# First expert stage with its output product turned to tokens by features, and the end of the first attention in another order

## The chip, the cores and the metric

The kernel runs on the 8 cores of one Trainium2 chip, one program on every core with 4 of the 32 batch items each. The time is the device time in microseconds (us) of the slowest core, the median of several executions. The cores don't exchange anything; the spans of the profiled execution lie within 0.5 us of each other, and all rows below are those of the slowest core.

## The reference, cut to what matters

x is 128 tokens by 128 features per batch item, the context 77 by 128. Four sublayers follow one another, each adds to x:

```
x += tanh(g_xattn[0]) * attention(norm(x), ctx)        # 16 heads of 8, rotary positions
x += tanh(g_ffn[0]) * norm(decode(...)) * ln_g + ln_b  # "spikes": see below
x += tanh(g_xattn[1]) * cross_attention(norm(x), ctx)  # one wide head, D = 128
x += tanh(g_ffn[1]) * moe(norm(x))                     # 4 of the experts per token, and a shared one
```

The second sublayer is the one whose expert stage changes:

```
c = sigmoid(norm(x) @ W_enc + b_enc) @ W_s2c + b_s2c   # 64 features per token
gates = softmax of the top 2 of 8 logits (c @ Wr + br), zero elsewhere
y = sum_e gates[:, e] * (relu(c @ W1[e] + b1[e]) @ W2[e] + b2[e])     # M = 64 in, 128 hidden, 64 out
decode(...) = sigmoid(y @ W_c2s + b_c2s) @ W_dec + b_dec
```

The kernel works the sigmoids out as hyperbolic tangents.

## The kernel before, in words

The 4 batch items form two groups of two (NB = 2, so GT = 256 tokens side by side). Every engine has one instruction stream, written out by hand in an order of its own; semaphores join them, and an instruction that waits holds all behind it on its engine. There is no scheduler.

**First attention.** 16 units u of four heads (QUADS = 4 units per item). For each: scores on TensorE, maximum and shift on VectorE (L931, L937), a transpose by TensorE, two exponentials on ScalarE (L684, L687: full width and 16-bit), their difference as a 16-bit second part on GpSimd (`second_part`, L595), and the weighted sum on TensorE (`weigh`). After the four units of an item `output_sum`, `output_inverse`, `output_divide`, `out_turn`, `out_project` and `residual0` (L945 to L961) finish it. Items 0 and 1 are group 0 and begin the second sublayer while items 2 and 3 are still in the attention.

**Second sublayer, per group g.** `front_norm`, `front_encode`, `front_tanh`, `front_input` give c; `front_high` (L718, L723) keeps it whole in `c` and in its high part in `cs`, and `front_input_low` (L976) adds the low part. `front_logits`, `vector_logits`, `vector_gates` and `scalar_exp` (L218 to L289, L238) work out the gates as tokens by experts (`router_d`) and split them for `front_gates` (L295), a transpose to experts by tokens, which ScalarE copies to `gt` (L300). Per expert n (0 to 7 of group 0, 8 to 15 of group 1) there are `hidden(n)` on TensorE (L1450, L1451), `relu(n)` on ScalarE (L733), `spread_gate0(n)` on TensorE (L1462: the gate of this expert spread over 128 partitions), `gated0(n)` on VectorE (L988: gate times hidden activation, `hp`), and `expert_out(n)` on TensorE (L1478, 256 columns, all experts summed in one bank of the matrix memory), ahead of them `expert_bias` (L1472, L1473). Then come `tail_high` (L740), `tail_low`, `tail_spikes`, `tail_tanh`, `tail_decode`, and the norm with `tail_centre` (L1002) and `tail_add` (L1011), which gives x to the second attention (`a_norm_`, `a_rows` L133, `a_turn` L139, `a_turned_rows` L144, `a_queries` L1515, `a_scores` L1524, `a_shift` L1028 and L1032, `a_exps` L774, `a_turn_weights` L1538, `a_attend` L1545, `a_residual` L1072).

**Last sublayer.** `b_norm_`, `b_rows`, `b_turn`, `b_high`, `b_low`, `b_logits` (L1555) and then 48 blocks `up(n)` (L305 to L307), n below 24 for group 0. Group 1 walks through its second sublayer's tail and its attention between them.

`keep_warm(bank, k)` is k products of nothing with 512 columns (L1322). The weights of the last sublayer come by DMA into a ring of 8 buffers; ScalarE rounds each piece to its high part (`piece_high_`, L695), and GpSimd makes the low part from both (`piece_low_`, L600). Pieces 0 to 2 are the small weights of the second sublayer, `small` (3) to `small + 7` those of the last one. An inverse square root of a norm is a power on GpSimd (`pool_inverse`, L125 and L128).

## Time and profile before

| | |
|---|---|
| median of 3 runs | 144.75 us (144.72 to 144.77) |
| time of the profiled execution | 143.34 us |
| its span, slowest core | 141.5 us (cores 141.0 to 141.5) |
| TensorE busy | 131.2 us, 93% of the span |
| VectorE, ScalarE, GpSimd busy | 102.5, 71.4, 57.7 us |
| granted TensorE clock | 1.0 on every core |

The profiled execution is one run of the program: its own time is 1.84 us above its span, and 1.41 us below the median of the timed runs. TensorE's busy share also holds the products of nothing, so 93% doesn't say that its useful work bounds the kernel. The order of the work, and what waits for what, stands in the chain and in the timelines.

### The profile page before, as it was taken

How to read it: one execution, taken by the hardware profiler on the slowest of the kernel's cores; microseconds unless marked ns; L12 is line 12 of the kernel's file. 1: busy time of each engine (PE TensorE's matmuls, PEld its weight loads, DVE VectorE, ACT ScalarE, POOL GpSimd, SP SyncE). 2: the span in 40 equal slices, each digit the busy share in tenths (PEclk: the TensorE clock that was granted, in tenths of full speed). 3: DMA queues.
4: the chain of work that ended last, by engine and by line, in shares of the span. 5: the costliest groups of instructions: out<-in, count | busy, mean ns of one | idle time of the engine just before them, and what ended most of it. 6: DMA issues, size and time to landing. Idle time of an engine off the chain costs nothing.

```text
span 141.5 us, 3063 instructions; the slowest of 8 cores (141.0 to 141.5 us)
## 1 busy us (share of the span) xinstructions
PE 131.2 (93%) x1012; PEld 111.8 (79%) x1012; DVE 102.5 (72%) x342; ACT 71.4 (50%) x167; POOL 57.7 (41%) x68
## 2 busy tenths in 40 slices
PE   6986999999798999898999999979999999999992
PEld 2364778878565887535798999979999999999991
DVE  0489999999428761594968798699869757766673
ACT  3053797699756695625854754333333433332330
POOL 8406689678798789722660166300200000000000
PEclk9999999999999999999999999999999999999999
DMA  4759897000008189100000000000000010000001
GB/s 123 170 127 251 246 297 267 0 0 7 0 0 201 37 255 293 61 0 2 5 0 0 0 0 5 0 0 5 0 5 0 5 37 0 0 2 5 0 0 37
DMA packets 4929, 8.64 MB, mean 61 GB/s; under 512 B 655, under 2 KB 2704, under 8 KB 4896
## 3 DMA queue, kind: packets, MB, share of 16 engines
q1 hardware_dynamic: 4834, 8.16, 20.7%
q0 software_dynamic: 80, 0.29, 0.7%
q8 instruction: 8, 0.13, 0.4%
q14 instruction: 7, 0.06, 0.2%
HBM read 8.19 MB, written 0.26 MB: 60 GB/s over the span
## 4 chain that ended last, share of the span: by engine, by line
PE 60%; DVE 17%; POOL 12%; issue 5%; ACT 3%; DVEq 0%; POOLq 0%; ACTq 0%
PE bank L1623 14%; PE bank L305 8%; PE bank L306 8%; PE bank L307 8%; PE bank L1322 4%; DVE a_mx L931 4%; POOL w1l L600 3%; POOL w2l L600 2%; PE bank L1478 2%; PE bank L1333 2%; DVE a_ss L937 2%; DVE a_qz L1151 2%; POOL l_sel L647 2%; POOL wsl L600 2%; POOL a_p L595 2%
## 5 line engine op out<-in xcount | busy, mean ns | idle before, releaser
L796 ACT ACTIVATE si<-bank 128x256 f32<-128x256 f32 x48 | 18.4, 384 | 32.4 <-PE bank L307 32.3
L1623 PE MATMUL bank<-l_w,gated 128*128 128x128 f32 x192 | 28.6, 274 | 0.0
L1103 DVE TENSOR_TENSOR gated<-bank,si 128x256 f32<-128x256 f32 x48 | 20.2, 420 | 6.8 <-ACT si L796 5.9
L1623 PEld LDWEIGHTS bank<-l_w,gated 128*128 128x128 f32 x192 | 25.1, 190 | 0.0
L595 POOL TENSOR_TENSOR a_p<-a_p 77x512 f16<-77x512 f32 x16 | 18.3, 1153 | 4.8 <-ACT a_p L687 3.7
L305 PE MATMUL bank<-xh,w1l 128*128 128x256 f32 x48 | 17.9, 373 | 0.0
L306 PE MATMUL bank<-xl,w1h 128*128 128x256 f32 x48 | 13.6, 282 | 0.0
L1322 PE MATMUL bank<-idle 128*128 128x512 bf16 x36 | 12.4, 462 | 1.2 <-DVE idle L1160 1.2
L307 PE MATMUL bank<-xh,w1h 128*128 128x256 f32 x48 | 13.5, 281 | 0.0
L307 PE MATMUL bank<-xh,w2h 128*128 128x256 f32 x48 | 13.4, 279 | 0.0
L306 PE MATMUL bank<-xl,w2h 128*128 128x256 f32 x48 | 13.3, 278 | 0.0
L305 PE MATMUL bank<-xh,w2l 128*128 128x256 f32 x48 | 13.3, 278 | 0.0
L1333 PE MATMUL bank<-a_kb,a_qz 128*128 128x308 f32 x32 | 11.7, 452 | 1.4 <-DVE a_qz L1151 1.1
L684 ACT ACTIVATE a_p<-bank 77x512 f32<-77x512 f32 x16 | 9.5, 592 | 3.7 <-PE bank L1344 2.5
L600 POOL TENSOR_TENSOR w1l<-ring,w1h 128x768 fp32r<-128x768 f32 x4 | 7.3, 1824 | 9.6 <-DVE router_parts L289 7.0
L1113 DVE TENSOR_TENSOR gated<-bank,gated 128x256 f32<-128x256 f32 x16 | 6.7, 420 | 5.0 <-PE bank L1602 5.0
L1130 DVE SCALAR_TENSOR_TENSOR x<-bank,l_gx,x 128x128 f32<-128x128 f32 x32 | 9.6, 342 | 0.9 <-PE bank L1623 0.5
L1344 PEld LDWEIGHTS bank<-const,a_ss 128*77 128x77 f32 x64 | 7.9, 147 | 2.7 <-DVE a_ss L937 0.5
L1344 PE MATMUL bank<-const,a_ss 128*77 128x128 f32 x64 | 9.7, 273 | 0.4 <-DVE a_ss L937 0.4
L687 ACT ACTIVATE a_p<-bank 77x512 f16<-77x512 f32 x16 | 9.4, 585 | 0.0
L1478 PE MATMUL bank<-gated,we 128*128 128x256 f32 x32 | 9.3, 384 | 0.0
L306 PEld LDWEIGHTS bank<-xl,w1h 128*128 128x128 f32 x48 | 9.2, 192 | 0.1
(213 smaller groups left out, 313.3 us busy)
## 6 DMA issues: line engine op xcount, KB each, us to landing
ring<-in_w SPq DMA_DIRECT2D x8, 384.0 KB, 9.1
l_w<-in_w SPq DMA_DIRECT2D x4, 384.0 KB, 7.5
wf<-in_wf SPq DMA_DIRECT2D x1, 526.5 KB, 5.0
ring<-in_ws SPq DMA_DIRECT2D x2, 256.0 KB, 6.4
we<-in_ws SPq DMA_DIRECT2D x1, 512.0 KB, 8.3
a_wa<-in_wa SPq DMA_DIRECT2D x3, 128.0 KB, 4.3
wl<-in_wl SPq DMA_DIRECT2D x1, 265.0 KB, 5.5
x<-in_x SPq DMA_DIRECT2D x1, 256.0 KB, 3.2
```

The lines of the kernel that those rows point to most:

```text
L305: nc.tensor.matmul(out, w_low, m_high, start=start, stop=False)
L306: nc.tensor.matmul(out, w_high, m_low, start=False, stop=False)
L307: return nc.tensor.matmul(out, w_high, m_high, start=False, stop=stop)
L595: nc.gpsimd.tensor_tensor(p2[:, u % 4, :], p32[:, u % 2, :], p1[:, u % 4, :], ALU.subtract)\
L600: nc.gpsimd.tensor_tensor(piece(low_of, i), came(i), piece(high_of, i).bitcast(F32), ALU.subtract)\
L796: nc.scalar.activation(si[:, n % 2, :], bank_h1[n % 2][:, 0:GT], ACT.Silu).then_inc(si_ready.sem, 1)
L1103: nc.vector.tensor_tensor(out, bank_h2[n % 2][:, 0:GT], si[:, n % 2, :], ALU.mult)\
L1322: nc.tensor.matmul(bank[:, :], idle[:, 0:128], idle[:, :], start=True, stop=True)
L1333: nc.tensor.matmul(bank_s[u % 2][:, 0:NQ * S].rearrange("t (j s) -> t j s", j=NQ), qz[:, c, b * T:(b + 1) * T], kb[:, :, b, :], start=True ...
L1344: last = nc.tensor.transpose(bank_t[u % 2][0:S, j * T:(j + 1) * T], ss[:, u % 3, j, :], ident)
L1478: nc.tensor.matmul(bank_y[:, 0:GT], we2[:, e * 2 * M0:(e + 1) * 2 * M0], hp[:, n % 3, :], start=False, stop=e == E0 - 1).then_inc(y_made.s ...
L1623: made = nc.tensor.matmul(sum_at(k, t), ag[:, n % 4, t * T:(t + 1) * T], w3[:, c * 128:(c + 1) * 128], start=first and (final or t == 0), ...
```

## The change

The output product of an expert is turned: the activation (128 hidden features by 128 tokens) is now the stationary side and the weight (64 columns) the moving one, so each expert gives tokens by features. A gate is then one number per partition, and VectorE scales and sums in one instruction per item (`add_expert`); the copies of gates over partitions (`spread_gate0`), the weights of that product and the memory for it are gone. The sum (128 tokens by 64 features, twice beside each other) is transposed back by TensorE in `expert_sum`, on top of the bias products.

```
-                def gated0(n):
-                    dve.wait_ge(r_ready.sem, n + 1)
-                    dve.wait_ge(g_made.sem, n + 1)
-                    if n >= 3:
-                        dve.wait_ge(y_made.sem, n - 2)
-                    nc.vector.tensor_tensor(hp[:, n % 3, :], bank_g[n % 2][:, 0:GT], r[:, n % 2, :], ALU.mult)\
-                        .then_inc(hp_ready.sem, 1)
+                def add_expert(n):
+                    g, e = divmod(n, E0)
+                    if e == 0:
+                        dve.wait_ge(router0.steps.sem, router0.steps.upto(g, 7))
+                    dve.wait_ge(y_made.sem, n + 1)
+                    for t in range(NB):
+                        made, gate = bank_e[n % 3][:, t * M0:(t + 1) * M0], router0.d[:, t, e:e + 1]
...
+                            dve.wait_ge(y_summed.sem, y_summed.upto(g, NB * (e - 1) + t + 1))
+                            last = nc.vector.scalar_tensor_tensor(out=out, in0=made, scalar=gate, in1=so_far,
+                                                                  op0=ALU.mult, op1=ALU.add)
+                        last.then_inc(y_summed.sem, 1)
...
-                def expert_out(n):
-                    g, e = divmod(n, E0)
-                    pe.wait_ge(hp_ready.sem, n + 1)
-                    nc.tensor.matmul(bank_y[:, 0:GT], we2[:, e * 2 * M0:(e + 1) * 2 * M0], hp[:, n % 3, :], start=False,
-                                     stop=e == E0 - 1).then_inc(y_made.sem, 1)
+                    pe.wait_ge(r_ready.sem, n + 1)
+                    for t in range(NB):
+                        last = nc.tensor.matmul(bank_e[n % 3][:, t * M0:(t + 1) * M0], r[:, n % 3, t * T:(t + 1) * T],
+                                                we2[:, e * 2 * M0:e * 2 * M0 + M0], start=True, stop=True)
+                    last.then_inc(y_made.sem, 1)
+
+                def expert_sum(g):
+
+                    pe.wait_ge(router0.ready.sem, g + 1)
...
+                    pe.wait_ge(y_summed.sem, y_summed.upto(g))
+                    for t in range(NB):
+                        last = nc.tensor.matmul(bank_y[:, t * T:(t + 1) * T], acc_twice[:, g, t, :], ident, start=False, stop=t == NB - 1,
+                                                skip_group_check=True)
+                    last.then_inc(sum_turned.sem, 1)
```

At the end of the first attention the last three second parts go from GpSimd to VectorE, GpSimd makes the first low weight parts between units, two constants of the second attention (`bqs`, `bvt`) are made on ScalarE, and the order on every engine is another. On VectorE:

```
-                        nc.vector.tensor_scalar(bqs[:, :], lcol("bq"), D ** -0.5, None, ALU.mult)\
-                            .then_inc(small_ready.sem, 1)
-                        dve.wait_ge(gate_tanh.sem, 1)
-                        nc.vector.tensor_scalar(bvt[:, :], lcol("bv"), tg[:, 1:2], None, ALU.mult)\
-                            .then_inc(small_ready.sem, 1)
                 front_rows(0)
-                output(B - 2)
+                second_part(UNITS - 3)
+                second_part(UNITS - 2)
+                output_sum(B - 2)
+                second_part(UNITS - 1)
+                output_inverse(B - 2)
+                output_divide(B - 2)
                 residual0(B - 2)
                 output_sum(B - 1)
                 output_inverse(B - 1)
+                front_input_low(0)
                 front_logits(0)
                 output_divide(B - 1)
                 router0.vector_gates(nc, dve, 0)
-                front_input_low(0)
-                residual0(B - 1)
-                front_norm(1)
                 for e in range(E0):
-                    gated0(e)
+                    add_expert(e)
                     if e == 2:
+                        residual0(B - 1)
+                        front_norm(1)
+                    if e == 5:
                         front_rows(1)
                 tail_low(0)
...
                     tail_centre(0, t)
+                front_input_low(1)
                 tail_add(0)
                 a_norm_(0)
-                front_input_low(1)
```

GpSimd's part of it:

```
-                for u in range(UNITS):
+                for u in range(UNITS - DRAIN):
                     second_part(u)
-                    if u == UNITS - 4:
-                        f_norm.pool_inverse(nc, pool, 0, exponent)
-                        pool.wait_ge(f_norm.rows.sem, f_norm.rows.upto(0))
-                piece_low_(0)
-                piece_low_(1)
+                    if u in (6, 9):
+                        piece_low_((6, 9).index(u))
+                f_norm.pool_inverse(nc, pool, 0, exponent)
...
                 piece_low_(2)
+                piece_low_(small)
...
-                for i in range(small, small + 4):
-                    piece_low_(i)
+                piece_low_(small + 1)
                 d_norm.pool_inverse(nc, pool, 0, exponent)
                 pool.wait_ge(f_done.sem, f_done.upto(0))
                 a_norm.pool_inverse(nc, pool, 0, exponent)
+                for i in range(small + 2, small + 4):
+                    piece_low_(i)
```

Of the two last output transfers, one is issued by ScalarE instead of SyncE. Both stood on SyncE before, one behind the other.

On TensorE the orders differ most at the beginning of group 1's experts, beside the second attention of group 0. Before, from the first `hidden` of group 1 (`cs` is c in its parts, `wsl` and `wsh` the low and high weights, `idle` the product of nothing, `l_a_xn` the normed rows of the second attention):

```order
L1450 MATMUL bank<-cs,wsl 128x256 [waits r_ready,c_ready]
L1451 MATMUL bank<-cs,wsh 128x256
L1450 MATMUL bank<-cs,wsl 128x256 [waits r_ready]
L1451 MATMUL bank<-cs,wsh 128x256
L1322 MATMUL bank<-idle 128x512 x3
L139 MATMUL bank<-const,l_a_xn 128x128 [waits a_norm_rows,dn_ready]
L139 MATMUL bank<-const,l_a_xn 128x128 [waits a_norm_rows]
L1322 MATMUL bank<-idle 128x512
L1515 MATMUL bank<-l_a_xt,wl 128x256 [waits a_norm_full]
L1322 MATMUL bank<-idle 128x512 x2
L1524 MATMUL bank<-kt,l_qt 128x77 [waits q1_ready]
```

Now, from the product of expert 9 on, which follows three `hidden` and the product of expert 8 (`gated` is the buffer that holds the activations, L1493 the turned expert product):

```order
L1493 MATMUL bank<-we,gated 128x64 [waits r_ready,y_summed]
L1493 MATMUL bank<-we,gated 128x64
L1349 MATMUL bank<-idle 128x512 x2
L139 MATMUL bank<-const,l_a_xn 128x128 [waits a_norm_rows,dn_ready]
L139 MATMUL bank<-const,l_a_xn 128x128 [waits a_norm_rows]
L1477 MATMUL bank<-cs,wsl 128x256 [waits r_ready]
L1478 MATMUL bank<-cs,wsh 128x256
L1493 MATMUL bank<-we,gated 128x64 [waits r_ready,y_summed]
L1493 MATMUL bank<-we,gated 128x64
L1548 MATMUL bank<-l_a_xt,wl 128x256 [waits a_norm_full]
L1477 MATMUL bank<-cs,wsl 128x256 [waits r_ready]
L1478 MATMUL bank<-cs,wsh 128x256
```

Two expert products (of experts 8 and 9) and one more `hidden` now stand ahead of the transpose L139, and a `hidden` with a product between it and the queries (L1548).

On ScalarE, from the exponential of group 1's router to the last activation, before:

```order
L238 ACTIVATE router_ex<-router_d 128x16 [waits router0_steps]
L144 COPY l_a_xt<-bank 128x256 [waits ot_ready,p2_ready,a_norm_turned,x_done,w_done]
L762 ACTIVATE l_qt<-bank,bqs 128x256 [waits small_ready,q1_made]
L733 ACTIVATE si<-bank,wf 128x256 [waits hp_ready,z_made] x2
L300 CAST gt<-bank 128x256 [waits router0_turned]
L774 ACTIVATE l_ex<-l_ss 128x154 [waits ss1_ready]
L780 COPY l_pt<-bank 77x256 [waits p_turned]
L733 ACTIVATE si<-bank,wf 128x256 [waits hp_ready,z_made]
L881 ACT_TABLE_LOAD
```

The same stretch now:

```order
L238 ACTIVATE router_ex<-router_d 128x16 [waits router0_steps]
L729 ACTIVATE gated<-bank,wf 128x256 [waits ot_ready,z_made,p2_ready,y_made,x_done,w_done]
L729 ACTIVATE gated<-bank,wf 128x256 [waits y_made,z_made]
L144 COPY l_a_xt<-bank 128x256 [waits a_norm_turned]
L729 ACTIVATE gated<-bank,wf 128x256 [waits y_made,z_made]
L758 ACTIVATE l_qt<-bank,bqs 128x256 [waits small_ready,q1_made]
L729 ACTIVATE gated<-bank,wf 128x256 [waits y_made,z_made] x2
L300 CAST gt<-bank 128x256 [waits router0_turned]
L770 ACTIVATE l_ex<-l_ss 128x154 [waits ss1_ready]
L776 COPY l_pt<-bank 77x256 [waits p_turned]
L888 ACT_TABLE_LOAD
```

`relu(8)` and `relu(9)` moved from behind the queries to right behind the exponential, and `relu(10)` stands between the copy of the turned rows (L144) and the queries.

On GpSimd, at the beginning of group 0's experts, before and now (`wsl` L600 is piece 2 here, `w1l` and `w2l` are pieces of the last sublayer):

```order
L647 MEMSET l_sel 128x3072 [waits pv_done]
L600 TENSOR_TENSOR wsl<-ring,wsh 128x384 [waits piece_high,c_ready]
L652 DMA l_sel<-in_sel 18x3072 [waits ot_ready,p2_ready,sel1_zeroed,x_done,w_done]
L125 TENSOR_SCALAR f_norm_work<-f_norm_mv 128x2 [waits f_norm_steps]
L128 TENSOR_TENSOR f_norm_work<-f_norm_work,exponent 128x2 [waits f_norm_steps]
L607 TENSOR_TENSOR x<-x,gl 128x256 [waits f_norm_rows,gl_ready] x2
L600 TENSOR_TENSOR w1l<-ring,w1h 128x768 [waits piece_high]
L600 TENSOR_TENSOR w2l<-ring,w2h 128x768 [waits piece_high]
L600 TENSOR_TENSOR w1l<-ring,w1h 128x768 [waits piece_high]
L600 TENSOR_TENSOR w2l<-ring,w2h 128x768 [waits piece_high]
L125 TENSOR_SCALAR d_norm_work<-d_norm_mv 128x2 [waits d_norm_steps]
```

```order
L599 TENSOR_TENSOR wsl<-ring,wsh 128x384 [waits piece_high,c_ready]
L599 TENSOR_TENSOR w1l<-ring,w1h 128x768 [waits piece_high]
L647 DMA l_sel<-in_sel 18x3072 [waits ot_ready,p2_ready,sel1_zeroed,x_done,w_done]
L125 TENSOR_SCALAR f_norm_work<-f_norm_mv 128x2 [waits f_norm_steps]
L128 TENSOR_TENSOR f_norm_work<-f_norm_work,exponent 128x2 [waits f_norm_steps]
L606 TENSOR_TENSOR x<-x,gl 128x256 [waits f_norm_rows,gl_ready] x2
L599 TENSOR_TENSOR w2l<-ring,w2h 128x768 [waits piece_high]
L125 TENSOR_SCALAR d_norm_work<-d_norm_mv 128x2 [waits d_norm_steps]
L128 TENSOR_TENSOR d_norm_work<-d_norm_work,exponent 128x2 [waits d_norm_steps]
L125 TENSOR_SCALAR a_norm_work<-a_norm_mv 128x2 [waits a_norm_steps,f_done]
L128 TENSOR_TENSOR a_norm_work<-a_norm_work,exponent 128x2 [waits a_norm_steps]
L599 TENSOR_TENSOR w1l<-ring,w1h 128x768 [waits piece_high]
```

Two of the four weight pieces ahead of the inverse of `d_norm` now stand behind the inverse of `a_norm`, where they wait for nothing else.

## Rows read from the trace of the kernel before

**Rows 1.** Windows: window and length, busy us (instructions) of PE, PEld, DVE, ACT, POOL, PEclk, DMA share, GB/s.
```profile
43.70:53.90 10.20, 9.74 (x56) 7.41 (x56) 7.22 (x26) 8.01 (x17) 8.04 (x9) 1.00 0.62 165
80.00:138.00 58.00, 57.23 (x495) 56.77 (x494) 44.71 (x151) 21.15 (x57) 7.03 (x9) 1.00 0.01 4
```

**Rows 2.** The chain that ended last, in order of time: start, us, what (56 to 76).
```profile
56.75 1.76 POOL w2l L600
...
62.22 0.66 PE bank L1322 x3
...
67.46 0.12 PE bank L1450
...
68.67 0.62 DVE x L1072 x2
...
73.38 0.39 PE bank L1555 x4
...
75.13 0.88 PE bank L1478 x4
```

**Rows 3.** Timeline of VectorE, 41 to 43: start, us, line, operation [idle before, releaser].
```profile
41.84 0.62 DVE L945 TENSOR_REDUCE bank<-bank 128x144 f32<-128x432 f32 x1 [1.52 <-PE bank L1358]
...
42.82 0.17 DVE L218 TENSOR_TENSOR router_lg<-bank,wf 128x16 f32<-128x16 f32 x1
```

**Rows 4.** Timeline of ScalarE, 41 to 54, the same columns.
```profile
41.65 0.47 ACT L718 ACTIVATE c<-bank,c_bias 128x256 f32<-128x256 f32 x1 [1.40 <-PE bank L1398]
...
43.72 0.22 ACT L238 ACTIVATE router_ex<-router_d 128x16 f32<-128x16 f32 x1 [0.83 <-DVE router_d L230]
...
50.10 0.95 ACT L733 ACTIVATE si<-bank,wf 128x256 f32<-128x256 f32 x2
50.95 0.82 ACT L695 CAST w1h<-ring 128x768 fp32r<-128x768 f32 x1
...
53.90 0.37 ACT L740 CAST ys<-bank 128x256 fp32r<-128x256 f32 x1 [0.53 <-PE bank L1478]
```

**Rows 5.** Timeline of all engines, 57 to 63: the norm's end, the second c.
```profile
58.87 0.47 ACT L723 ACTIVATE cs<-bank,c_bias 128x256 fp32r<-128x256 f32 x1
...
59.62 0.62 DVE L1011 SCALAR_TENSOR_TENSOR x<-dn,d_norm_work,x 128x128 f32<-128x128 f32 x2 [0.87 <-POOL d_norm_work L128]
...
61.00 0.42 DVE L976 TENSOR_TENSOR cs<-c,cs 64x256 fp32r<-64x256 f32 x1
...
62.39 0.60 DVE L133 TENSOR_SCALAR l_a_xn<-x,a_norm_mv,a_norm_work 128x128 f32<-128x128 f32 x2
```

**Rows 6.** Timelines of TensorE and VectorE, 62 to 75: attention and last sublayer of group 0.
```profile
62.88 0.49 PE L139 MATMUL bank<-const,l_a_xn 128*128 128x128 f32 x2
...
65.18 0.67 PE L1524 MATMUL bank<-kt,l_qt 128*128 128x77 f32 x4
...
71.34 0.60 DVE L133 TENSOR_SCALAR l_b_xn<-x,b_norm_mv,b_norm_work 128x128 f32<-128x128 f32 x2 [0.64 <-POOL b_norm_work L128]
...
74.07 0.47 PE L305 MATMUL bank<-xh,w1l 128*128 128x256 f32 x1
```

**Rows 7.** Timeline of ScalarE, 62 to 70: router exponential and table load.
```profile
62.35 0.22 ACT L238 ACTIVATE router_ex<-router_d 128x16 f32<-128x16 f32 x1 [1.57 <-DVE router_d L230]
...
68.26 1.28 ACT L881 ACT_TABLE_LOAD   x1
```

**Rows 8.** Timelines of GpSimd and VectorE where both work at once.
```profile
26.40 1.16 POOL L595 TENSOR_TENSOR a_p<-a_p 77x512 f16<-77x512 f32 x1 [1.21 <-ACT a_p L687]
26.50 1.13 DVE L1213 TENSOR_SCALAR bvt<-wl,tg 128x128 f32<-128x128 f32 x1
...
61.56 0.69 POOL L128 TENSOR_TENSOR a_norm_work<-a_norm_work,exponent 128x2 f32<-128x2 f32 x1
61.75 0.28 DVE L227 TENSOR_TENSOR router_eq<-router_lg 128x128 f32<-128x128 f32 x1
```

**Rows 9.** Timeline of SyncE's queue at the end of the program.
```profile
139.12 0.82 SPq L586 DMA_DIRECT2D out_x<-x  x2
```

More of the change, by code:

```diff
@@ L310 @@
 TURN_LAG = 2
+DRAIN = 3
 TAIL = 5
@@ L366, in build @@
         small_in = signal("small_in", 32)
-        wf_in, wl_in, sel0_in, sel1_in = (signal(f"{n}_in", 16) for n in ("wf", "wl", "sel0", "sel1"))
+        wf_in, wl_in, sel1_in = (signal(f"{n}_in", 16) for n in ("wf", "wl", "sel1"))
         we2_in = signal("we2_in", 16)
@@ L856, in _ @@
                 piece_high_(small)
-                front_keep(0)
-                for e in range(E0):
+                for e in range(3, E0):
                     relu(e)
-                    if e in (3, 5, 7):
-                        piece_high_(small + (e - 1) // 2)
+                    if e == 3:
+                        front_keep(0)
+                    if e in (4, 6, 7):
+                        piece_high_(small + e // 2 - (1 if e < 7 else 0))
                 tail_high(0)
@@ L878, in _ @@
                 a_turned(0)
-                relu(E0 + 2)
                 nc.scalar.activation(table[:, :], tg[:, 0:1], ACT.Silu)
-                for e in range(3, E0 - 1):
+                for e in range(5, E0):
                     relu(E0 + e)
                 b_high(0)
-                relu(2 * E0 - 1)
                 for n in range(G * CH):
@@ L1241, in _ @@
                 router0.vector_gates(nc, dve, 1)
+                for e in range(3):
+                    add_expert(E0 + e)
                 a_shift(0)
-                gated0(E0)
+                add_expert(E0 + 3)
                 a_totals(0)
-                gated0(E0 + 1)
+                add_expert(E0 + 4)
                 a_residual(0)
                 b_norm_(0)
-                gated0(E0 + 2)
-                gated0(E0 + 3)
+                for e in range(5, E0):
+                    add_expert(E0 + e)
                 b_rows(0)
-                for e in range(4, E0 - 1):
-                    gated0(E0 + e)
                 b_low(0)
-                gated0(2 * E0 - 1)
                 b_logits(0)
@@ L1473, in expert_bias @@
-                    nc.tensor.matmul(bank_y[:, 0:GT], high, gt0[:, g, :], start=False, stop=False)
-                def expert_out(n):
-                    g, e = divmod(n, E0)
-                    pe.wait_ge(hp_ready.sem, n + 1)
-                    nc.tensor.matmul(bank_y[:, 0:GT], we2[:, e * 2 * M0:(e + 1) * 2 * M0], hp[:, n % 3, :], start=False,
-                                     stop=e == E0 - 1).then_inc(y_made.sem, 1)
+                    nc.tensor.matmul(bank_y[:, 0:GT], low, gt0[:, g, :], start=True, stop=False, skip_group_check=True)
@@ L1481, in tail_spikes @@
+                    nc.tensor.matmul(bank_y[:, 0:GT], high, gt0[:, g, :], start=False, stop=False, skip_group_check=True)
+                    pe.wait_ge(y_summed.sem, y_summed.upto(g))
[3 more added lines that the diff above has]
+                    last.then_inc(sum_turned.sem, 1)
                 def tail_spikes(g):
```

177 lines of the change are left out of this document (98 added, 79 removed).

## The prediction, made before the changed kernel was run

> **What bounds the kernel now.** I read the windows first, for the stages: from 80 to 138 TensorE is busy 57.23 of 58.00 us at a granted clock of 1.00 [rows 1]. The 48 blocks of the last sublayer run back to back, and nothing that shortens another engine there matters. So the change is worth what it does to the moment at which the first block, up(0), can begin: 74.07 in this execution [rows 6]. In the first expert stage (43.70 to 53.90) no engine is idle much: TensorE 9.74 of 10.20 us, ScalarE 8.01, GpSimd 8.04, VectorE 7.22 [rows 1]. TensorE's share there holds products of nothing and products that stretch while they wait, so I read what ends each step from the timelines. Then the chain of waits: GpSimd's weight pieces until 58.5, the norm's end, a hidden product, the turned rows of the second attention, its scores, its residual at 68.67, b_norm, up(0), and two expert products inside the first block [rows 2]. Last the timelines, for the eight points of time that the sum needs: c at 41.65, the exponential of the gates at 43.72 and the high part of y at 53.90 on ScalarE [rows 4], the norm added at 59.62 and the second c's low part at 61.00 [rows 5], the turn of the attention's rows at 62.88, its scores at 65.18, and b_rows at 71.34 [rows 6].
>
> **Prices.** A relu of 256 columns costs .47 us, two behind each other .95, so .45 each [rows 4]. A product of nothing costs .66/3 = .22, a hidden product .12 per part [rows 2]. The new expert product has no row: two full precision products with 64 moving columns and 128 weights each. From above: the old expert product with 256 columns cost .88/2 = .44 [rows 2]. From below: its columns fall by half (2 x 64 for 256, both items), .22. The nearest row in kind is that of the router's logits, four products with 128 x 128 stationary data that change every time and only 8 columns: .39 [rows 2]. Loads of the stationary side, not columns, pace such products, so I take .44 and keep .22 for the range. add_expert has two instructions with 64 columns; one with 128 columns costs .62/2 = .31 [rows 2], below is .17, the price of 16 columns [rows 3]; I take .25, half a microsecond per expert with both. The Trainium skill ("VectorE: DVE Perf Modes", section "The TRN2 errata — SBUF-src ops pay a fixed extra latency per instruction") prices a matmul by the larger of 60 cycles and 6 plus its columns, whatever stands still; by that an item's product takes 29 ns, an estimate, the relus alone would pace group 1, and the sum below would be about 1.3 less (144.8). The row with 8 columns and .39 speaks against it.
>
> **The attention's end (up to 43.7).** bvt leaves VectorE, 1.13 us at 26.50 [rows 8]. Most of it is a wait for GpSimd's second part, and TensorE's units have slack of a fraction there: I give it a gain of .3 for c. The piece that GpSimd makes between units 9 and 10 pushes the norm's inverse back by about as much. So c comes about .25 earlier, at 41.4 (41.65) [rows 4]. Against it, output_sum of the last item (41.84) and the logits (42.82) [rows 3] now stand behind residual0(2) on VectorE, whose projection stands behind front_input(0) on TensorE: logits 43.5, so the exponential is at 44.4 for 43.72 [rows 4]: +.7.
>
> **Group 0's experts.** The low part of c is now ahead of the gates, so hidden(0) no longer waits for nine steps of the router and TensorE could begin 2.8 us earlier. But relus 0 to 7 stand behind that exponential on ScalarE, with the same work as before: 8.01 us of the window [rows 1], less .2 for the exponential, less the last cast of .8 [rows 4], which is now behind relu(7): 7.0, and .4 of gaps. 44.4 + 7.4 = 51.8 for the end of relu(7). Then product .44, adds .5 with a hand-over, two transposing products .75 with the hand-overs: 53.5, the last cast of ScalarE (.8) lies beside it, high part of y at 54.0 for 53.90 [rows 4]: **+.1**. What the turned product saves on TensorE, eight spread gates, is off the path here.
>
> **The norm's end.** Before, the weight pieces until 58.51 held d_norm's inverse back, and tail_add waited .87 for it [rows 2, 5]. That is gone: the inverse could be done .6 earlier. But the low part of the second c now stands ahead of tail_add. cs is there at 58.87 + .47 + .1 = 59.45, plus .42: tail_add at 59.9 for 59.62 [rows 5]: **+.25**, .35 with the shift. The gates' exponential gains about as much, since that low part no longer stands behind it: 62.1 for 62.35 [rows 7].
>
> **Group 1 beside the second attention.** Here products move ahead of the path. TensorE's turn of the attention's rows (62.88 [rows 6]) now stands behind the products of experts 8 and 9, and these need relus that stand behind the exponential. relu(8) 62.2 to 62.65; product 62.7 to 63.15; hidden .23; relu(9) is done at 63.1; product to 63.85; two of nothing .44: the turn starts at 64.3, **+1.4**. relu(10) comes before the queries on ScalarE, and its product before them on TensorE: another +.6, scores at 67.2 for 65.18 [rows 6], **+2.0**. The residual comes at 70.5 for 68.67 [rows 2], +1.8 (the expert's sums that stood between the shift and it on VectorE are shorter). The table load of 1.28 us [rows 7] now ends near 71.0 with three relus (13 to 15) behind it, with three products and six adds: 71.0 + 3 x .45, product .44, adds .6, hand-overs .3: 73.7 to 74.3, and b_rows is behind these adds: 74.2 for 71.34 [rows 6]. The way from b_rows to up(0) was 74.07 - 71.34 = 2.73 [rows 6], in which four experts were worked off; now it holds the turn, the copies, xl: 2.3. up(0) at 76.5: **+2.4** in all.
>
> **What comes back.** The last two expert products stood inside the first block: .88 [rows 2]. They are gone from there: -.9. The last output transfer is on another queue. The second issue stood behind the first; .82 for both [rows 9], of which .41 is the first; its data come .3 after the first's, so .15 is gained. Memory (sel0, its transfer) and the constants on ScalarE at unit 4 cost nothing: ScalarE has slack there; without it, .3 once, at the attention.
>
> **The sum.** +2.4 - .9 - .15 = +1.35, rounded **+1.4**: 143.34 becomes 144.7 for an execution like the profiled one, and 144.75 becomes **146.1** as a median, by the same difference. With the expert product at .22, five or six of them on the path give back 1.1: 145.0. With adds at .31, +.2.
>
> **The rivals.**
>
> Contention of GpSimd with VectorE, 148.2. Piece 2 and two of the large pieces (1.8 us each, [rows 2]) were held behind the router's steps by their order or a wait; now they start with c (43.6) and behind a_norm's inverse (62.5), exactly beside the routers' steps. For it: bvt, an instruction of 128 columns, took 1.13 us beside GpSimd's second part and ended with it [rows 8]. Against it: the comparison L227 took its usual .28 beside GpSimd's power, which is a tiny one [rows 8]. If VectorE's steps with two operands from its memory wait for the piece, piece 2 holds group 0's gates by .8 and the others group 1's by 1.3: 146.1 + 2.1 = 148.2. The Trainium skill ("SBUF — State Buffer", section "Who interferes with whom") states that the two engines share a port pair under an exclusive lock, and that a VectorE instruction with two inputs from that memory contends with GpSimd's. The bvt row agrees in size, though bvt has one such input of size and a scalar.
>
> Faster, 144.3 to 143.3. This is the case where group 0's experts aren't paced by ScalarE. If relus fill the gaps as hidden products come (TensorE's pace would be .65 per expert from 44.6), high part of y is at 52.2 instead of 54.0: 146.1 - 1.8 = 144.3. If the turn's queueing in group 1 then falls into idle time of the path as well (-1.0): 143.3. For it: hidden starts 2.8 us earlier, and the gates leave the path. Against it: ScalarE's 8.01 us of 10.20 [rows 1]. It decides at 1.4 us: high part of y before 52.6.
>
> No change, 144.75: the earlier start in group 0 gives just what the order in group 1 takes.
>
> Clock, about 147.5: TensorE has fewer products of nothing ahead of group 1 (2 for 6, 2 for 3), and its granted clock falls for a while. The rows show only 1.00 [rows 1]; a low grant for the 1.4 us in which it works at half speed would give +1.4.
>
> **How the numbers follow.** Orders cost what they seem to, .38. Contention, .22. Clock, .05. No change, .08. Faster, .27. So slower .65. The time is that of the likeliest, 146.1. The range: down to 143.3, the further end of the faster case, which also takes in the cheap product (145.0); up to 148.3 for contention with the dear adds. Outside I leave about .1 below and .1 above. The likeliest case's own range is 145.0 to 146.4. Within .2% (.3 us) I couldn't tell a change from none.
>
> **What the profile after would show.** Group 0: relu(0) right behind the exponential near 44.5, the high part of y at 54.0; at 52.6 or earlier the faster case holds. tail_add behind L976 and not behind GpSimd. Group 1: relu(8) released by the exponential; the turn of a_norm's rows 1 us or more behind its rows, TensorE busy with expert products in between; b_rows released by the adds, not by GpSimd's power; up(0) at 76.5 and no expert product after it. An expert product of .44; if it is .22, the price was wrong. For contention: L227, L253 and L256 above .3 us each while L600 runs, and at their usual .28 without it. The forecast would be wrong above all if ScalarE's work before relu(7) is less than I counted, or if the wait for the experts in group 1 falls where the attention waits anyhow.

## The result and the profile after

The changed kernel takes **154.86 us** (154.17 to 155.50) where the kernel before takes 144.74: a ratio of 1.073, 95% interval 1.067 to 1.078. I had forecast 146.1 with a range up to 148.3. The direction was right and the size was not: 10.1 us instead of 1.4. Of the runs below only those of e1 include slow ones (three of five, in which the cores of one die took over 1% longer than those of the other), and its ratio is that of the other two.

Two lines of the profile's table in 40 slices already say where: TensorE's busy share, and the clock that it was granted, in tenths:

```profile
PE   6977999997959999848996899998999999999993
...
PEclk9999999999996555985579999999999999999999
```

The table of the cores (span, mean granted clock) says that it isn't one core's misfortune, and that spans follow the clock:

```profile
core 1: 149.5 us, clock 0.954
...
core 4: 152.4 us, clock 0.922
...
core 6: 148.8 us, clock 0.966
```

Before, in the profiled execution, all spans lay within 141.0 and 141.5 at 1.00. That execution (143.34) was one of the kernel's rarer ones. In 31 of the 37 executions of it that were timed beside the experiments, one to four of the eight cores had a mean clock of .988 and spans of 142.5 to 143.6 us, and the time was 144.32 to 145.42; in the other six no core had, and it was 143.43 to 144.38. So a median of 144.7 to 144.9 for the kernel before already holds a fall of the clock that costs about 1.4 us. No trace shows where, as none was taken of such an execution.

The windows of the slowest core (4) give the stages, with the columns of [rows 1]:

```profile
42.50:45.50 3.00, 1.22 (x8) 0.79 (x7) 2.83 (x11) 0.94 (x3) 1.03 (x2) 1.00 0.12 13
46.50:61.00 14.50, 14.43 (x66) 13.66 (x66) 5.93 (x25) 7.78 (x16) 6.64 (x7) 0.53 0.47 129
...
66.50:68.00 1.50, 0.17 (x1) 0.20 (x2) 0.74 (x4) 1.01 (x3) 1.47 (x2) 0.90 0.00 0
68.00:77.00 9.00, 8.25 (x33) 7.07 (x35) 6.17 (x19) 2.01 (x7) 3.48 (x3) 0.50 0.01 3
90.00:148.00 58.00, 57.23 (x494) 56.77 (x493) 44.43 (x151) 21.57 (x59) 7.02 (x9) 1.00 0.01 4
```

The last row is the last sublayer: 57.23 of 58 us busy, the same number as before [rows 1]. All of the loss lies ahead of it. On this core there are two falls of the clock to half, from 46.5 to 61 and from 68 to 77, and TensorE is nearly empty ahead of each: busy 1.22 of 3.00 us and .17 of 1.50. The cores differ: cores 1 and 3 were busy 1.23 of 3.00 us in the first gap and had no fall behind it (1.00 from 46 to 62), fell in the second place like all the others, and once more from 78 to 84 (.54 and .55).

What TensorE waited for, in its timeline on core 4 (the columns of [rows 3]):

```profile
45.30 0.39 PE L1477 MATMUL bank<-cs,wsl 128*128 128x256 f32 x1 [1.73 <-ACT v L853]
...
67.83 1.08 PE L1493 MATMUL bank<-we,gated 128*128 128x64 f32 x4 [2.00 <-ACT gated L729]
...
70.84 0.63 PE L139 MATMUL bank<-const,l_a_xn 128*128 128x128 f32 x2
...
75.54 0.97 PE L1557 MATMUL bank<-kt,l_qt 128*128 128x77 f32 x4
...
85.92 0.39 PE L305 MATMUL bank<-xh,w1l 128*128 128x256 f32 x1
```

The first wait is that of hidden(1): it overwrites the bank of the values of the second attention, and ScalarE copies them out (L853) only behind the router's exponential. The second is that of expert 8's product, whose relu stands behind the same exponential of group 1. The last row is up(0): 85.92 for 74.07 [rows 6], +11.9; less the .9 that came back from the first block that makes 11.0, and the spans differ by 10.9. So the moment at which the last sublayer begins does tell everything, as the prediction had it.

And a third thing, on VectorE and GpSimd, again on core 4:

```profile
66.39 0.28 DVE L227 TENSOR_TENSOR router_eq<-router_lg 128x128 f32<-128x128 f32 x1
67.72 3.13 DVE L133 TENSOR_SCALAR l_a_xn<-x,a_norm_mv,a_norm_work 128x128 f32<-128x128 f32 x2 [0.76 <-POOL a_norm_work L128]
```
```profile
67.19 1.81 POOL L599 TENSOR_TENSOR w1l<-ring,w1h 128x768 fp32r<-128x768 f32 x1
68.95 1.82 POOL L599 TENSOR_TENSOR w2l<-ring,w2h 128x768 fp32r<-128x768 f32 x1
```

The two instructions that make the attention's normed rows took 3.13 us; before they took .60 [rows 5]. They end with GpSimd's second large piece (67.72 + 3.13 = 70.85, 68.95 + 1.82 = 70.77). It is so on all 8 cores (3.13 on each).

### The profile page after: what moved, and what is told of

Same layout as the page of the kernel before. It is cut to its first block, busy times and chain, and to the rows that moved or that the text cites. A ratio compares the mean times of both kernels' runs of the same rounds, so it can differ in the third digit from the quotient of the medians.

```text
span 152.4 us, 3122 instructions; the slowest of 8 cores (148.8 to 152.4 us)
## 1 busy us (share of the span) xinstructions
PE 137.3 (90%) x1026; PEld 121.8 (80%) x1029; DVE 107.6 (71%) x359; ACT 71.4 (47%) x169; POOL 52.5 (34%) x63
## 4 chain that ended last, share of the span: by engine, by line
PE 64%; DVE 11%; POOL 10%; issue 6%; ACT 5%; DMA 2%; DVEq 0%; ACTq 0%; POOLq 0%
PE bank L1655 13%; POOL a_p L594 8%; PE bank L305 7%; PE bank L1493 7%; PE bank L307 7%; PE bank L306 7%; DMA x<-in_x 2%; PE bank L1477 2%; PE bank L139 2%; PE bank L1349 2%; PE bank L1414 2%; PE bank L1360 2%; PE bank L1425 1%; PE bank L1478 1%; PE bank L1634 1%
## 5 line engine op out<-in xcount | busy, mean ns | idle before, releaser
L1493 PE MATMUL bank<-we,gated 128*128 128x64 f32 x64 | 13.6, 359 | 3.8 <-ACT gated L729 3.8
L1493 PEld LDWEIGHTS bank<-we,gated 128*128 128x128 f32 x64 | 12.9, 280 | 4.6 <-issue 4.1
L594 POOL TENSOR_TENSOR a_p<-a_p 77x512 f16<-77x512 f32 x13 | 14.9, 1154 | 2.1 <-ACT a_p L683 1.8
L1349 PE MATMUL bank<-idle 128*128 128x512 bf16 x26 | 10.7, 532 | 1.5 <-DVE idle L1187 1.2
L1014 DVE SCALAR_TENSOR_TENSOR acc<-bank,router_d,acc 128x64 f32<-128x64 f32 x24 | 5.6, 279 | 5.3 <-PE bank L1493 5.3
```

What stands on the lines that cost most here:

```text
L594: nc.gpsimd.tensor_tensor(p2[:, u % 4, :], p32[:, u % 2, :], p1[:, u % 4, :], ALU.subtract)\
L1349: nc.tensor.matmul(bank[:, :], idle[:, 0:128], idle[:, :], start=True, stop=True)
L1493: last = nc.tensor.matmul(bank_e[n % 3][:, t * M0:(t + 1) * M0], r[:, n % 3, t * T:(t + 1) * T], we2[:, e * 2 * M0:e * 2 * M0 + M0], start ...
```

## The experiments

### Are contention and clock one cause or two?

Theory A: GpSimd's pieces hold VectorE's rows, TensorE waits for them, and that wait brings the clock down. Theory B: two causes. The clock falls after TensorE's own empty stretches, and the rows are a loss of their own. Four kernels were to tell them apart.

**e1_pieces_back**, on GpSimd:

```
-                piece_low_(small + 1)
+                for i in range(small + 1, small + 4):
+                    piece_low_(i)
                 d_norm.pool_inverse(nc, pool, 0, exponent)
                 pool.wait_ge(f_done.sem, f_done.upto(0))
                 a_norm.pool_inverse(nc, pool, 0, exponent)
-                for i in range(small + 2, small + 4):
-                    piece_low_(i)
```

> The changed kernel, but the low parts of the two large weight pieces stand ahead of d_norm's inverse on GpSimd again, as before the change. Theory A (contention starts it): the normed rows of the second attention on VectorE go back from 3.13 us to .60 for the two, TensorE no longer waits for them, and with that wait the second fall of its granted clock (66.7 to 73.3 on core 6) is gone too: 2.5 us of wait and some 3 us of half clock, 154.9 becomes about 149.5. Theory B (clock and contention are two causes): the rows go back to .60, but TensorE's idle time of 2.0 us before the product of expert 8 stays and the granted clock still falls to .50 after it: 154.9 becomes about 152.4. If contention isn't the cause, the rows stay above 3 us.

Measured: 154.65 as the median of all five runs, ratio 1.075 (1.065 to 1.085), against 1.073 with the pieces behind. The rows went back to their old time, here on core 2:

```profile
64.07 0.60 DVE L133 TENSOR_SCALAR l_a_xn<-x,a_norm_mv,a_norm_work 128x128 f32<-128x128 f32 x2 [0.77 <-POOL a_norm_work L128]
```

The time didn't, and the clock still fell: .57 from 65 to 73 on that core, with TensorE busy .47 of 2.50 us ahead of it. Theory A is gone: the fall doesn't need the wait for the rows. Theory B's mechanism holds, its number (152.4) doesn't. Core 2 had no fall in group 0 and has a span of 147.3, where the cores of the changed kernel without that fall (1 and 3) have 149.5 and 149.3: there the 2.2 us that the rows give back are seen. Core 0 has 152.3, for it stood at half clock from 47 to 61 as core 4 did in the changed kernel. The time is the slowest core's, and how long that one falls outweighs what the rows give back.

**e2_warm_first** and **e3_warm_both**, on TensorE (both lines; e2 has the first only):

```
                 hidden(0)
+                keep_warm(bank_t[0], 8)
                 hidden(1)
...
                 hidden(E0 + 1)
+                keep_warm(bank_y, 8)
                 expert_out(E0)
```

> The changed kernel with 8 products of nothing (1.8 us) in the 1.7 to 2.0 us of idle time between the first two hidden products of group 0. Theory B (TensorE's idle time starts the falls): the first fall of the granted clock (from 46 to 50 on most cores, to 61 on core 4) is gone on every core; the high part of y comes 1.4 us earlier on most cores and 4 on the slowest one, the second fall stays: 154.9 becomes about 153. Theory A (contention starts it, here the comparison that took .90 beside piece 2): the first fall stays, 154.9.

> As the one before, and 8 more products of nothing in the 2.0 us of idle time ahead of the product of expert 8. Theory B: the granted clock is 1.00 nearly everywhere, the normed rows still take 3.13 us: about 150. Theory A: the second fall stays, since the wait for the normed rows is still there: about 152.5.

Measured: 151.80 (1.051, 1.045 to 1.058) and 151.25 (1.048, 1.040 to 1.055), so more gained than expected by the first cover (153) and less by the second (150). The fall in group 0 is gone with the first cover, on all eight cores: the windows of core 0 of e2 show 2.95 of 3.00 us busy in the old gap and a clock of 1.00 after it. The second fall stays (.66), behind the second gap that e2 leaves open (.50 of 2.50 busy); the three slowest cores fall once more, from 80 to 85 (.50):

```profile
42.50:45.50 3.00, 2.95 (x19) 1.73 (x18) 2.83 (x11) 0.64 (x3) 1.47 (x2) 1.00 0.00 0
46.00:61.00 15.00, 13.41 (x93) 11.04 (x93) 8.46 (x39) 10.59 (x25) 7.51 (x9) 1.00 0.55 143
62.00:64.50 2.50, 0.50 (x6) 0.51 (x5) 1.70 (x9) 1.05 (x3) 1.97 (x3) 1.00 0.00 0
66.00:76.00 10.00, 8.01 (x39) 6.53 (x39) 6.74 (x27) 4.31 (x10) 2.97 (x3) 0.66 0.00 0
```

With both covers two of the eight cores have no fall at all, and they say what the rest of the kernel costs without one. From the table of cores of e3:

```profile
core 1: 145.8 us, clock 0.999
...
core 4: 145.9 us, clock 1.000
core 5: 149.0 us, clock 0.977
```

The other six still fell for a while from 66 or 68 on, after TensorE's wait for the second of the rows (1.22 us on core 0). Cores 1 and 4 have the same wait of 1.22 us and didn't fall. So a fall can follow the wait for the rows too, though not each time, and e1 shows that it isn't needed. The time is that of the slowest core, which is why 151.25 is little better than 151.80 while its cores without a fall gained more.

**e4_all** has both covers, the two large pieces behind attention_bias(0), and piece 2 behind a wait for group 0's router.

> Both sets of products of nothing, and the two large pieces and piece 2 behind the routers' steps on GpSimd. Clock 1.00 everywhere, normed rows .60, the comparison .28 (it was .90). What is left is what I forecast for the orders alone: 146.1. If the orders cost more than I worked out, 147 to 148.5; if they cost nothing, 144.7 or less.

Measured: 148.67 (1.029, 1.023 to 1.036), and not 146.1 nor a clock of 1.00 everywhere. The rows take .60 and L227 .28. Three cores (0, 4 and 5) are without a fall:

```profile
core 0: 144.1 us, clock 1.000
core 1: 145.7 us, clock 0.976
...
core 4: 144.3 us, clock 1.000
```

From 145.8 to 144.3: contention costs about **1.5 us** at full clock, not 2.5. In e4 the rows are there at 64.06, but TensorE turns them only at 65.15, behind the products of experts 8 and 9, so 1.1 us of a delay of the rows costs nothing. And 144.3 is still 2.8 above the kernel before, where I had forecast 1.4 for the orders. The five other cores fell from 74 on, behind a third gap. TensorE's timeline of core 4, which has the gap and didn't fall, shows it (1.02 us ahead of expert 13's product). The changed kernel has it too, 1.02 long on all its cores; it is what cores 1 and 3 fell behind at 78:

```profile
65.15 0.38 PE L139 MATMUL bank<-const,l_a_xn 128*128 128x128 f32 x2
66.46 0.63 PE L1494 MATMUL bank<-we,gated 128*128 128x64 f32 x4 [0.69 <-DVE acc L1007]
...
68.14 0.67 PE L1558 MATMUL bank<-kt,l_qt 128*128 128x77 f32 x4
...
72.81 0.63 PE L1494 MATMUL bank<-we,gated 128*128 128x64 f32 x4 [1.02 <-ACT gated L730]
...
74.38 0.63 PE L1494 MATMUL bank<-we,gated 128*128 128x64 f32 x4 [0.27 <-ACT gated L730]
75.97 0.58 PE L139 MATMUL bank<-const,l_b_xn 128*128 128x128 f32 x2 [0.53 <-DVE l_b_xn L133]
77.75 0.38 PE L305 MATMUL bank<-xh,w1l 128*128 128x256 f32 x1
```

The turn of the rows at 65.15 (forecast 64.3), the scores at 68.14 (67.2), up(0) at 77.75 (76.5). Between the products of experts 13 and 15 lie 1.57 us; I had the relus at .45 each. relu(13) waits for the table load; expert 13's product for relu(13); and hidden(15) stands behind that product on TensorE, so relu(15) waits for it.

### Is it the order of group 1?

**e5_attention_first**, on TensorE and ScalarE (on VectorE the sum of expert 15 goes behind b_rows; small + 2 stands ahead of d_norm's inverse and small + 3 behind attention_bias(0) on GpSimd; 2 and 4 products of nothing around expert 15's product):

```
                 expert_out(E0)
                 hidden(E0 + 2)
-                expert_out(E0 + 1)
-                keep_warm(bank_y, 2)
                 a_turn(0)
+                expert_out(E0 + 1)
                 hidden(E0 + 3)
-                expert_out(E0 + 2)
                 a_queries(0)
+                expert_out(E0 + 2)
...
                 a_exps(0)
+                relu(E0 + 5)
                 a_turned(0)
+                relu(E0 + 6)
+                relu(E0 + 7)
                 nc.scalar.activation(table[:, :], tg[:, 0:1], ACT.Silu)
-                for e in range(5, E0):
-                    relu(E0 + e)
```

> On top of the run with both covers (products of nothing in the two gaps, weight pieces out of VectorE's way: 148.7, undisturbed cores 144.1 to 144.4), the order of group 1 is changed: the turn of the attention's rows, its queries and its weights' turn each stand ahead of the next expert product, the relus 13 to 15 ahead of the table load on ScalarE, and the sum of expert 15 behind b_rows on VectorE. Theory C (the order of group 1 costs the remaining 2.8 us): the first block of the last sublayer begins 3 us earlier, near 74.7, and undisturbed cores have a span of 141.0 to 141.5: 144.0 to 144.8 as a median. Rival: the new product itself makes group 1 longer (two products of .43 per expert and six adds on VectorE), and most of the 2.8 us stays: 147.5.

Measured: **143.86**, ratio .994 (.990 to .997), all cores 141.0 to 141.9 at a clock of 1.00, and no core with a fall in any of the five runs. The same instructions of core 4:

```profile
64.35 0.39 PE L139 MATMUL bank<-const,l_a_xn 128*128 128x128 f32 x2
...
66.66 0.56 PE L1560 MATMUL bank<-kt,l_qt 128*128 128x77 f32 x4
72.85 0.58 PE L139 MATMUL bank<-const,l_b_xn 128*128 128x128 f32 x2 [0.51 <-DVE l_b_xn L133]
74.62 0.39 PE L305 MATMUL bank<-xh,w1l 128*128 128x256 f32 x1
```

up(0) comes 3.1 us earlier than in e4, and the gap ahead of expert 13's product is gone. Theory C stands against its rival: the turned product isn't to blame. The orders of four engines and the places of two pieces were changed together, and how much each gives isn't known. At full clock the kernel is as fast as before (141.0 to 141.9 against 141.0 to 141.5); the 1.0 us in the medians (143.86 against 144.86) is the fall that most executions of the kernel before have and these don't.

**e6_low_behind**: on VectorE `front_input_low(1)` behind `tail_add(0)` and `a_norm_(0)`.

> As the run before, and the low part of the second c stands behind tail_add and a_norm's moments on VectorE again, as before the change. Theory: tail_add begins .6 us earlier (its wait on GpSimd is gone), the residual of the attention with it, and group 1's own exponential .4 later: .3 to .6 faster than the run before. Rival: what is gained for the rows is lost for the experts, which now pace the end: no difference.

Measured: 144.36 (.998, .996 to .999), so not faster; .5 slower by the medians, with intervals that touch. The rows came 1.0 us earlier (62.53 for 63.48 on core 4), b_rows .1 earlier: the rival was right, the experts pace the end of group 1.

**e7_act_order** is e6 with 3 products of nothing for the 8 in group 0, and on ScalarE:

```
-                router0.scalar_exp(nc, act, 0)
                 act.wait_ge(v1_made.sem, 1)
                 nc.scalar.copy(v1[:, :], bank_s[1][0:S, :]).then_inc(v1_ready.sem, 1)
                 relu(0)
+                router0.scalar_exp(nc, act, 0)
                 relu(1)
...
                 front_tanh(1)
+                piece_high_(small + 3)
```

> As the run before, and on ScalarE in group 0 the copy of the values and relu(0) stand ahead of the router's exponential, and the last large cast behind the tail's tanh. That takes away the reason of TensorE's idle time of 1.7 us (hidden(1) waits for the copy of the values), so only 3 products of nothing stand there. Expected: the clock stays at 1.00, the high part of y comes 1 us earlier: 142.5 to 143.5. If ScalarE doesn't pace group 0's experts, no change against the run before.

**e8_low_ahead** is e7 with the low part of c ahead of tail_add, as in e5.

> The fastest kernel so far (order of ScalarE in group 0 changed, 143.1), but the low part of the second c ahead of tail_add again, as in the changed kernel. In the pair of runs without ScalarE's new order, the low part ahead was .5 faster (143.9 against 144.4), since the experts and not the rows paced the end of group 1: 142.6 here. If the difference of that pair was scatter: 143.1.

Measured: 143.10 (.988, .985 to .991) and **142.68** (.986, .981 to .990). Their intervals overlap, so the two aren't told apart. ScalarE's timeline of e8, against [rows 4]:

```profile
43.51 0.58 ACT L853 COPY v<-bank 77x512 f32<-77x512 f32 x1 [0.86 <-PE bank L1453]
44.44 0.20 ACT L238 ACTIVATE router_ex<-router_d 128x16 f32<-128x16 f32 x1
...
53.64 0.37 ACT L737 CAST ys<-bank 128x256 fp32r<-128x256 f32 x1 [2.23 <-PE bank L1514]
```

The high part of y comes at 53.64, for 53.90 before and 54.48 in e4, and up(0) at 73.75 for 74.07. This is the fastest version: 2.2 us below the kernel before (144.86), a gain of under 2%. Its cores have 140.0 to 140.4, so 1.1 us of that is faster work at full clock and the rest the fall that it doesn't have.

**e9_no_cover** is e8 without the added products of nothing.

> The same kernel without the added products of nothing (none between the first two hidden products of group 0, none ahead of the product of expert 8, 2 instead of 6 before b_turn). The order alone has taken away the 1.7 us of idle time in group 0, but 2.0 us ahead of the product of expert 8 stay. Theory B: no fall in group 0, a fall of the granted clock behind 64 on most cores, 2 to 3 us: 145 to 146. If the order alone were the whole cause, 142.6 to 143.1.

Measured: 146.55 (1.014, 1.009 to 1.019), half a microsecond above what I expected. Group 0 has no fall without any cover: the gap's reason is gone. The gap ahead of expert 8's product stays, and the clock falls behind it on every core of the profiled run, and on seven of them again from 72 or 74 on. In its other runs single cores have no fall and spans of 139.8 to 140.3, those of e8. Windows of core 3:

```profile
60.00:64.00 4.00, 2.00 (x12) 1.83 (x11) 3.05 (x16) 1.42 (x4) 0.89 (x2) 0.67 0.01 2
64.00:68.00 4.00, 4.00 (x18) 3.73 (x18) 2.20 (x12) 1.59 (x4) 2.49 (x2) 0.50 0.00 0
72.00:76.00 4.00, 2.80 (x15) 1.93 (x15) 3.04 (x14) 2.42 (x5) 2.76 (x4) 0.88 0.00 0
76.00:80.00 4.00, 4.00 (x21) 3.94 (x20) 2.49 (x12) 1.14 (x4) 0.53 (x1) 0.50 0.00 0
```

The fifteen added products of nothing, of which no other work needs a result, are worth 3.9 us here (146.55 against 142.68).

### The same causes, one at a time, in the kernel before

**b1_before_less_warm**: `keep_warm(bank_y, 2)` for 6, and none for 3, around the first hidden products of group 1.

> The kernel before, with 2 instead of 6 and none instead of 3 products of nothing around the first two hidden products of group 1. Theory B (idle time of TensorE brings the clock down): TensorE is idle for 1 us at 60 and .6 at 62, less than the 1.7 to 2.0 us after the change; if that is enough the granted clock falls to .50 in a part of the cores and the time is 146 to 149; if not, 144.7 stays.

Measured: 146.16 (1.010, 1.008 to 1.012), 1.3 us slower. The kernel before lives by its products of nothing as well; without seven of them TensorE is busy 1.39 of 3 us and its clock is .50 from 64 to 70, on core 4:

```profile
60.00:61.50 1.50, 0.55 (x3) 0.16 (x2) 1.40 (x7) 0.67 (x1) 0.42 (x2) 1.00 0.00 0
61.50:63.00 1.50, 0.84 (x6) 0.60 (x7) 1.40 (x7) 0.22 (x1) 0.62 (x1) 1.00 0.00 0
64.00:70.00 6.00, 5.97 (x21) 4.09 (x22) 2.60 (x12) 2.47 (x7) 0.84 (x2) 0.50 0.00 1
```

**b2_before_pieces_behind**: the opposite of e1, in the kernel before: small + 2 and small + 3 behind a_norm's inverse.

> The kernel before with one part of the change alone: the two large pieces small + 2 and small + 3 stand behind a_norm's inverse on GpSimd. Theory A, the part on contention: the two instructions of the attention's normed rows take 3.1 us for .60, TensorE waits for them, and the time is 2 us or more above the kernel before: 146.5 to 149, the upper end if the clock falls in that wait. Rival (VectorE's rows were slow in the changed kernel for another reason): 144.8, or less, since GpSimd is earlier at d_norm's inverse.

Measured: 148.59 (1.028, 1.022 to 1.033): this one part of the change costs 3.7 us by itself. On core 0, VectorE and then GpSimd:

```profile
61.89 3.48 DVE L133 TENSOR_SCALAR l_a_xn<-x,a_norm_mv,a_norm_work 128x128 f32<-128x128 f32 x2
65.29 0.28 DVE L253 TENSOR_TENSOR router_eq<-router_eq,const 128x128 f32<-128x128 f32 x1
```
```profile
61.72 1.81 POOL L600 TENSOR_TENSOR w1l<-ring,w1h 128x768 fp32r<-128x768 f32 x1
63.48 1.81 POOL L600 TENSOR_TENSOR w2l<-ring,w2h 128x768 fp32r<-128x768 f32 x1
```

The rows end where the second piece ends (65.3). With TensorE waiting for them (1.32 and 1.37 us on core 0) the clock fell on every core (.965 to .988).

**b3_before_pieces_split**: the kernel before with small + 3 behind attention_bias(0) on GpSimd and its cast behind front_tanh(1) on ScalarE.

> The kernel before with the weight pieces placed as in my fastest kernel: small + 3 behind the router's steps of group 1, its cast on ScalarE behind the tail's tanh. Question: how much of the gain of that kernel (1.7 us) has nothing to do with the turned product. If the placing alone does it: the cast no longer stands beside the last relus and GpSimd doesn't hold d_norm's inverse back, 143.8 to 144.3. If the gain needs the turned product: 144.8.

Measured: 143.25, ratio .992 (.988 to .995), faster than either case I had expected. So two moved instructions alone, with the old product, give about as much as e5. Most of it is again the clock: seven of its ten runs have no fall, where the kernel before has one in 31 of 37; its cores in the profiled run have 140.6 to 141.4, against 141.0 to 141.5. Why it falls less often isn't known. How much of e8's gain comes from the turned product stays open: .986 and .992 have intervals that overlap (.981 to .990, .988 to .995), e8's cores at full clock are another .6 to 1.0 us shorter, but they have ScalarE's new order as well, and no kernel has that product alone.

## Why the prediction was wrong, by its own steps

**The clock** is the step that failed most. I read the fewer products of nothing (2 for 6, 2 for 3) as a rival and gave it .05 and 1.4 us, for group 1 alone. The gaps were in front of me in two places of my own text: hidden(0) starts 2.8 us earlier while the relus stay behind the exponential at 44.4, which leaves TensorE nothing to do there (what it waits for, the copy of the values behind that exponential, I didn't see); and the turn of the rows behind relus that stand behind the exponential is the same gap once more. I booked such a gap at nothing because nobody on the path waited. Measured: cores of the changed kernel have spans of 148.8 to 152.4, and two cores of e3, which differs from it by products of nothing alone and had no fall, 145.8: so 3.0 to 6.6 us for the clock. I had also read a clock of 1.00 for the kernel before from one execution, while most of its executions have a fall.

**The contention** rival (.22) had the right kind of loss and the wrong place. It priced the router's steps beside the pieces at .8 and 1.3. L227 beside piece 2 did take .90 for .28 [rows 8]; but the large pieces caught the rows L133, 2.5 us, which begin in the same moment because both follow a_norm's inverse. Worth 1.5 us at full clock, and it feeds the clock's fall (b2). The row I set against it, L227 at its usual .28 beside GpSimd's power of two columns, told nothing about a piece of 768 columns.

**The orders** cost 2.8 us instead of 1.35 (e4, cores without a fall; compared core by core 2.9 to 3.3). The miss grows along the path, as e4 shows it: .6 when group 1 begins (tail_add 60.47 for 59.9, the exponential 62.72 for 62.1), .9 at the turn of the rows (65.15 for 64.3) and at the scores (68.14 for 67.2), 1.1 at the end of the table load (72.09 for 71.0), 1.4 at b_rows (75.58 for 74.2). Group 0 was sized short: my own terms end at 53.5, the .5 up to the 54.0 that I wrote has no term, and 54.48 was measured. The last .3 is the pace of experts 13 to 15, 1.57 us from product to product for the .9 I had. Two ends of ranges were .1 off as well: 148.2 and 146.1 with .2 for the adds make 148.4 and 146.3.

**What held.** The expert product of .44: from 63.56 to the next instruction at 63.99 it is .43 with 64 columns per item, where the old product took .44 with 256. The 29 ns per item that I had worked out from the Trainium skill ("VectorE: DVE Perf Modes", section "The TRN2 errata — SBUF-src ops pay a fixed extra latency per instruction") aren't seen here: it is .43 for the two items. The sums took .24 per instruction (.25 forecast). c on ScalarE at 40.95 on the slowest core and 41.16 in e4 (41.4), the exponential at 44.56 (44.4). The high part of y at 54.67 on core 1, where the clock had not fallen yet, and 54.48 in e4 (54.0). tail_add behind L991 and no longer behind GpSimd. No expert product inside the first block, .9 back. The faster case was refuted by its own test, high part of y before 52.6.

On one scale, of spans: 141.5 before, +2.8 for the orders (144.3), +1.5 for the held rows (145.8), +3.0 to 6.6 for the clock: 148.8 to 152.4. Each part is the difference of two measured spans, so their sum is no further evidence. That each has its own cause rests on e1 to e5, which take them away one after the other.

## What to carry to other kernels

An idle gap of an engine can cost time even if nobody waits for it: on TensorE add up what it has to do in every new gap, and either take away the reason (e7: one copy ahead of one exponential) or fill it. Read the clock of the kernel before from several executions too: one execution at 1.00 doesn't say that the median has no fall. When a large GpSimd operation is moved, look at what begins on VectorE in the same moment; above all where both are released by the same instruction. And when a chain of small steps goes over three engines, one table load ahead of it stretches all that follows, since each step waits for the one before and not for its own engine.

## What the runs showed of the hardware

GpSimd holds VectorE up only in some forms. Beside two large GpSimd pieces the two TENSOR_SCALAR from memory to memory took 3.13 us for .60, and the TENSOR_TENSOR with two operands from memory .90 for .28 beside the smaller piece 2, which takes 1.00; the sums, which read the matrix memory and one operand, kept their time, here on core 6 of the changed kernel:

```profile
47.98 1.81 POOL L599 TENSOR_TENSOR w1l<-ring,w1h 128x768 fp32r<-128x768 f32 x1 [4.29 <-ACT w1h L691]
49.19 0.47 DVE L1014 SCALAR_TENSOR_TENSOR acc<-bank,router_d,acc 128x64 f32<-128x64 f32 x2 [0.80 <-PE bank L1493]
```

The Trainium skill ("SBUF — State Buffer", section "Who interferes with whom") states that a VectorE instruction in a two-port mode and one of GpSimd exclude each other, the one that issues second being blocked in full until the first has finished, that two inputs from that memory contend with GpSimd's reads, and that an instruction with at most one such input outside the two-port modes isn't touched. The traces agree with the second and the third: .90 with two inputs, .47 with one. The rows end with the second piece, as the first would have it (70.85 and 70.77), but whether L133, which has one input of size, ran in such a mode no run shows.

The granted clock has two levels, 1.00 and .50 (2.4 and 1.2 GHz); a value between them in a window is the mean of a stretch in which it changed. It fell behind stretches in which TensorE was busy .17 of 1.50, .50 of 2.50, 1.22 of 3.00 and 1.39 of 3.00 us. It doesn't fall each time: on core 1 of the changed kernel TensorE was busy 1.23 of 3.00 us in the same gap as on core 4, and the clock stayed at 1.00. From 78 on, behind the third gap, it fell there as well:

```profile
42.50:45.50 3.00, 1.23 (x10) 0.79 (x8) 2.83 (x11) 0.77 (x3) 1.20 (x2) 1.00 0.15 15
46.00:62.00 16.00, 14.15 (x96) 11.50 (x95) 9.48 (x42) 11.36 (x24) 7.50 (x9) 1.00 0.43 131
78.00:84.00 6.00, 5.57 (x27) 4.91 (x27) 3.10 (x13) 1.40 (x5) 1.82 (x1) 0.54 0.00 0
```

The cores of one execution differ in it, and with them the times of one kernel: 154.17 to 155.50 for the changed one, 143.41 to 145.42 for the one before, 142.14 to 143.10 for e8, in whose six runs no core falls.
